# Eight-core adjacency attention, last stage: the spread of the wide maxima, the subtractions and the weight products of two outputs change places

**Trace summary.** How to read it: one execution, slowest core, us unless ns; L and a number is a source line. 1 busy time by engine, 2 the same in 40 slices (tenths; PEclk the granted TensorE clock), 3 DMA queues, 4 the chain that set the end, 5 groups by cost and what they waited for, 6 DMA issues and landing times.

```text
span 455.7 us, 10558 instructions; the slowest of 8 cores (453.1 to 455.7 us)
## 1 busy us (share of the span) xinstructions
PE 432.6 (95%) x4083; PEld 378.2 (83%) x4083; DVE 405.5 (89%) x953; ACT 357.1 (78%) x704; POOL 75.0 (16%) x131
## 2 busy tenths in 40 slices
PE   8788999778999999999999999999999999999986
PEld 8677988567888888888888888888888888988774
DVE  2798859899999999999999999999999994858985
ACT  1244789999998999889889898989899853648692
POOL 1136400023325221223010101011010000000000
DMA  7828400355867697767765655555646210830001
GB/s 214 247 61 113 68 2 2 46 78 76 117 112 105 105 145 132 102 109 108 116 101 89 106 94 106 90 107 79 119 72 122 37 47 25 234 91 1 2 1 37
DMA packets 38530, 41.24 MB, mean 90 GB/s; under 512 B 5680, under 2 KB 29392, under 8 KB 38480
## 3 DMA queue, kind: packets, MB, share of 16 engines
q0 software_dynamic: 16432, 24.93, 38.3%
q1 hardware_dynamic: 21280, 14.69, 11.6%
q10 hardware_dynamic: 768, 0.95, 0.7%
HBM read 61.65 MB, written 3.83 MB: 144 GB/s over the span
## 4 chain that ended last, share of the span: by engine, by line
PE 77%; DVE 10%; ACT 7%; DMA 3%; issue 1%; SPq 0%; DVEq 0%; ACTq 0%
PE acc L1275 30%; PE acc L1287 30%; PE acc L235 6%; DMA work<-in_x 3%; PE acc L1405 2%; ACT work L435 1%; ACT yv L561 1%; ACT work L555 1%; DVE work L804 1%; DVE yv L791 1%; PE turn L1178 1%; DVE stats L712 1%; PE acc L1353 1%; PE acc L1352 1%; PE acc L1348 1%
## 5 line engine op out<-in xcount | busy, mean ns | idle before, releaser
L1287 PE MATMUL acc<-yv,work 128*128 128x257 f16 x1352 | 169.3, 273 | 7.9 <-DVE work L750 6.2
L1275 PE MATMUL acc<-yv,work 128*128 128x258 f16 x1352 | 169.7, 273 | 0.0
L1287 PEld LDWEIGHTS acc<-yv,work 128*128 128x128 f16 x1352 | 130.5, 97 | 27.5 <-DVE work L750 7.6
L1275 PEld LDWEIGHTS acc<-yv,work 128*128 128x128 f16 x1352 | 130.8, 97 | 18.3
L435 ACT ACTIVATE work<-work,bcol 128x256 f32<-128x256 f32 x338 | 142.0, 502 | 5.1 <-DVE work L750 5.1
L804 DVE SCALAR_TENSOR_TENSOR work<-work 128x256 f32<-128x256 f32 (+3 forms) x181 | 116.4, 646 | 1.6 <-ACT work L435 1.6
L750 DVE SCALAR_TENSOR_TENSOR work<-work 128x1280 f16<-128x1280 f16 (+1 forms) x65 | 100.1, 1542 | 3.0 <-ACT work L476 3.0
L476 ACT ACTIVATE work<-work 128x1280 f16<-128x1280 f32 (+1 forms) x65 | 84.9, 1307 | 7.3 <-DVE work L804 6.9
L341 POOL DMA_DIRECT2D work<-in_strips x65 | 35.4, 545 | 244.7 <-PE acc L1287 220.8
L235 PE MATMUL acc<-whi,ht 128*128 128x256 f16 (+2 forms) x224 | 39.8, 274 | 6.3 <-DVE ht L738 4.6
L235 PE MATMUL acc<-wlo,ht 128*128 128x256 f16 (+2 forms) x112 | 30.6, 274 | 0.0
(11 more groups left out here) (168 smaller groups left out, 544.9 us busy)
## 6 DMA issues: line engine op xcount, KB each, us to landing
work<-in_strips POOLq DMA_DIRECT2D x52, 320.0 KB, 5.0
work<-in_strips POOLq DMA_DIRECT2D x13, 384.0 KB, 5.5
xin<-in_x SPq DMA_DIRECT2D x13, 256.0 KB, 3.0
work<-h_rows SPq DMA_DIRECT2D x2, 1536.0 KB, 12.6
work<-in_x SPq DMA_DIRECT2D x3, 768.0 KB, 15.1
mask<-in_strips POOLq DMA_DIRECT2D x13, 128.0 KB, 5.6
h_rows<-hparts SPq DMA_DIRECT2D x13, 128.0 KB, 1.8
mask<-in_strips POOLq DMA_DIRECT2D x13, 80.0 KB, 5.7
```

The source lines that it names most:

```text
L1275: nc.tensor.matmul(bank_a(i)[:, 0:D + 2], a_ring[:, k % AR, j - a, c], yv[:, j, (Y_HI, Y_LO)[q], :], start=(j == 0 and q == 0), stop=(j == ...
L1287: mm = nc.tensor.matmul(bank_w(i)[:, 0:D + 1], x_ring[:, k % XR, q, j - a, c], yv[:, j, (V_HI, V_CROSS)[q], 0:D + 1], start=(j == 0 and q ...
```

**Starting point.**

- time, median of 3 (lowest to highest): 458.21 us (458.16 to 458.72)
- the profiled execution: time: 457.53 us
- its span, slowest core: 455.7 us (cores 453.1 to 455.7)
- granted TensorE clock, share of full speed: 0.993 to 1.000
- busy over the span: TensorE, VectorE, ScalarE: 95%, 89%, 78%
- weighted products (L1405), 415 us to the end: 25.4 us in 208 products
- subtractions (L1050), same stretch: 9.2 us in 6
- low parts (L1057), same stretch: 12.5 us in 8
- exponentials (L555 and L561), same stretch: 10.3 and 12.1 us

**Reference program.**

```python
def reference(x, adj, ...):          # x 3327 x 256, adj 3327 x 3327 of zeros and ones
    h = jnp.maximum(_layernorm(x), 0.0)
    x = x + _L0_gnn_ref(h, adj, adj, ...)        # first attention layer, most of the time
    h = jnp.maximum(_layernorm(x), 0.0)
    x = x + _L1_gnn_ref(h, adj, ...)             # second one: the stage of the change
    return x

def _L1_gnn_ref(x, adj, weight, bias, node_w, edge_w):
    node_att = jax.nn.softmax(x @ node_w, axis=0)
    h = x @ edge_w
    e = jnp.where(adj > 0, h @ h.T, NEG_BIG)
    edge_att = jax.nn.softmax(e, axis=1)
    output = adj * (node_att * edge_att) @ (x @ weight)
    return output + bias
```

**Patch.** On TensorE the spread of the wide maxima comes directly behind their turn, the turn of the sum of the node exponentials goes ahead of the last score block, and the turns and the weight products of outputs 2 and 3 move behind the products that they stood ahead of. On VectorE the reduction of that sum goes ahead of the last maximum, the first two wide subtractions go ahead of the last narrow low part, the last subtraction and the low part of block 6 move forward, and the row updates of outputs 2 and 3 stand behind the low parts of outputs 0 and 1. On ScalarE the exponential of the node logits comes three score copies earlier, and block 6 goes ahead of the high parts of outputs 2 and 3.

```diff
--- before.py
+++ after.py
@@ -178,7 +178,7 @@
         x_loaded = [sem(f"x_loaded{n}") for n in range(len(X_PARTS))]
         xin_loaded = [sem(f"xin_loaded{b}") for b in range(2)]
         ident_ok, u_ok, w_amax, amax_mm = sem("ident_ok"), sem("u_ok"), sem("w_amax"), sem("amax_mm")
-        nmx_mm, z_mm = sem("nmx_mm"), sem("z_mm")
+        nmx_mm, z_mm, z_in = sem("nmx_mm"), sem("z_mm"), sem("z_in")
         w_pow2, w_hi, w_split = (sem(n) for n in ("w_pow2", "w_hi", "w_split"))
         dve, st_ok, norm_ok = sem("dve"), sem("st_ok"), sem("norm_ok")
         xn_ok, xt_mm, xt_hi, xt_lo = sem("xn_ok"), sem("xt_mm"), sem("xt_hi"), sem("xt_lo")
@@ -595,19 +595,18 @@
                     exponent(1)
                 if n == NARROW_END + 7:
                     exponent_high(2)
-                if n == NARROW_END + 8:
+                if n == NARROW_END + 5:
                     act.wait_ge(zneg_ok, 1)
                     nc.scalar.activation(nodes[:, :], nodes_raw, ACT.Exp, bias=zmax_all, scale=unsc[:, G_ND:G_ND + 1], accum_out=zsum).then_inc(zexp_ok, 1)
             exponent(2)
             maxima_in(0)
-            for e in range(3, 6):
+            for e in range(3, 7):
                 exponent_high(e)
                 exponent(e)
             out_high(2)
             out_high(3)
-            for e in range(6, 8):
-                exponent_high(e)
-                exponent(e)
+            exponent_high(7)
+            exponent(7)
             for i in OUTS[:2]:
                 act.wait_ge(ot_mm, OUTS.index(i) + 1)
                 nc.scalar.activation(ot[:, :, i * P:i * P + min(P, OWN - i * P)],
@@ -1093,13 +1092,14 @@
             exp_low(1)
             biggest(NARROW_END + 8)
             biggest(NARROW_END + 9)
+            vec.wait_ge(z_mm, 2)
+            v.tensor_reduce(zsum_all, tr[1][:, 3 * P:4 * P], X, ALU.add).then_inc(z_in, 1)
             biggest(WIDE_END)
             assert NARROW_END + 10 == WIDE_END
             fold(0, WIDE_END)
-            vec.wait_ge(z_mm, 2)
-            step(v.tensor_reduce(zsum_all, tr[1][:, 3 * P:4 * P], X, ALU.add))
+            negate(0)
+            vec.wait_ge(z_in, 1)
             step(v.reciprocal(zinv, zsum_all))
-            negate(0)
 
             vec.wait_ge(negm_ok, 2)
             free(v.tensor_scalar(keep[:, :], negm[:, :], 0.5 * MASKED, None, ALU.is_lt))
@@ -1131,27 +1131,27 @@
                 v.scalar_tensor_tensor(out=x1own[i][0:m], in0=F_BANKS[i][0:m, 0:D], scalar=keep[0:m, i:i + 1],
                                        in1=x1own[i][0:m], op0=ALU.mult, op1=ALU.add).then_inc(f_ok, 1)
 
-            exp_low(2)
             less_biggest(3)
             less_biggest(4)
+            exp_low(2)
             less_biggest(5)
             exp_low(3)
             less_biggest(6)
             exp_low(4)
+            less_biggest(7)
             out_norm(2)
             out_norm(3)
-            less_biggest(7)
             exp_low(5)
+            exp_low(6)
             out_low(2)
             out_low(3)
-            exp_low(6)
             exp_low(7)
-            out_rows(2)
-            out_rows(3)
             out_norm(0)
             out_norm(1)
             out_low(0)
             out_low(1)
+            out_rows(2)
+            out_rows(3)
             out_copy(0)
             out_copy(1)
             out_rows(0)
@@ -1388,6 +1388,10 @@
                 if n == NARROW_END + 4:
                     pe.wait_ge(zmax_in, 1)
                     nc.tensor.transpose(tr[0][:, 2 * P:3 * P], zmax.broadcast_to([P, P]), ident[:, :]).then_inc(z_mm, 1)
+                if n == WIDE_END:
+                    pe.wait_ge(zexp_ok, 1)
+                    pe.wait_ge(bc_ok, 1)
+                    nc.tensor.transpose(tr[1][:, 3 * P:4 * P], zsum.broadcast_to([P, P]), ident[:, :]).then_inc(z_mm, 1)
                 score(n)
 
             pe.wait_ge(rows_ones, 2)
@@ -1435,13 +1439,10 @@
                 split_product(F_BANKS[i][0:w, 0:D], turned(i, w), wcols(WT, D)).then_inc(f_mm, 1)
 
             both(0, 0)
-            pe.wait_ge(zexp_ok, 1)
-            pe.wait_ge(bc_ok, 1)
-            nc.tensor.transpose(tr[1][:, 3 * P:4 * P], zsum.broadcast_to([P, P]), ident[:, :]).then_inc(z_mm, 1)
             both(0, 1)
             max_turn(0)
+            max_spread(0)
             both(1, 0)
-            max_spread(0)
             both(1, 1)
             both(2, 0)
             both(2, 1)
@@ -1449,14 +1450,14 @@
             for e in range(3, 6):
                 both(e, 0)
                 both(e, 1)
+            both(6, 0)
+            both(6, 1)
+            both(7, 0)
             out_turn(2)
             out_turn(3)
-            both(6, 0)
-            both(6, 1)
+            both(7, 1)
             out_weight(2)
             out_weight(3)
-            both(7, 0)
-            both(7, 1)
             out_turn(0)
             out_turn(1)
             out_weight(0)
```

**Estimate beforehand.** The prediction took the chain of waits behind the last score product, over VectorE, ScalarE and TensorE to outputs 0 and 1, as the bound; 0.8 + 1.4 - 0.9 + 0, taken as 1.3 to 1.4 us off 458.2, gave 456.8 us (456.1 to 457.6).

**After the run.** About level: a run takes 0.38% less time than it did.

| | before | after |
|---|---|---|
| time, median of 13 runs each | 458.21 us | 456.64 us |
| ratio, 95% interval | | 0.9962 (0.9951 to 0.9973) |
| profiled execution: time | 457.53 us | 456.84 us |
| its span, slowest core | 455.7 us | 455.0 us |
| cores' spans, median of each die | 454.9 and 454.9 us | 453.6 and 453.8 us |

The changed kernel is faster by 0.38% (0.27% to 0.49%), 1.7 us of 458.2. One slow execution of each kernel is not in the ratio: 489.62 us before, and 500.77 us after, where the cores of one die had a granted clock of 0.874 to 0.907.

What follows compares the result with a forecast made beforehand.

Steps and rivals of the forecast that it cites:

- the front of the stage: Behind the turn of the wide maxima: spread about 1.0 us and first wide exponential about 1.3 us earlier, 0.8 us reaching the last wide products.
- 1.4 us earlier, if they fit there: On TensorE: weight products of outputs 2 and 3 (1.42 us) move into its wait for the division of outputs 0 and 1.
- The term for what comes back: On VectorE: row updates of outputs 2 and 3, about 0.45 us each, ahead of the first turned copy, cost 0.9 us.
- both brakes: At the start of the stage: VectorE's total work stays the same, and TensorE idles some 0.6 us behind the turn.
- The node sum: Ahead of the last score block: ScalarE and VectorE have room, TensorE does one turn either way, worth 0.
- The prediction's strongest way to a slower time: TensorE limits (0.6 us lost), weight products delay last turns 1.4 us, updates 0.9 us, against 1.4 gained: 459.7 us; slower at 0.04.

**Why the prediction was right, and where its terms were off.**

The prediction named 456.8 us, within 456.1 to 457.6, and 456.64 us was measured (ratio 0.9962, 0.9951 to 0.9973). Direction and total held; three of its four terms were mis-sized, and their errors nearly cancelled, so that the total came this close is in part luck. Its sum was 0.8 us from the front of the stage, plus 1.4 us from moving weight products behind the last weighted products, minus 0.9 us that row updates give back, plus nothing for the sum of the node exponentials: 1.3 us, taken as 1.3 to 1.4. Within the stage the last row update came 1.55 us earlier, counted from the negation of the narrow maxima, on all cores alike.

**Main cause: the weight products of outputs 2 and 3 left the chain.** They took 1.42 us between the weighted products that outputs 0 and 1 need (`PE acc L235 x12` in the chain of the kernel before), and now stand behind them. Putting them alone back into the changed kernel made the division of output 0 1.52 us and the last row update 0.94 us later. Moving them alone in the kernel before made these 1.53 and 0.95 us earlier. So the prediction's step "1.4 us earlier, if they fit there" held for the division, and the move is worth 0.95 of the 1.55 us net of what comes back.

**The term for what comes back was right in kind, wrong in size and in cause.** The prediction took the two row updates on VectorE at their full 0.45 us each, 0.9 us. The distance from the division of output 0 to the first turned copy grew by 0.60 us only, from 1.69 to 2.29 us. With the row updates put behind the turned copies in the changed kernel just 0.21 us came off; the other 0.39 us is TensorE, where the weight products of outputs 2 and 3 (1.42 us) don't quite fit into the gap ahead of the turn of output 0, in which TensorE had waited 0.96 us. This turn started 1.25 us behind the division before and 1.64 us behind it after. The row updates (449.61 to 450.46 us on VectorE) run while TensorE ends these products and turns output 0 (from 449.74 us), so most of their 0.85 us is covered. The prediction set "if they fit there" as a condition and priced only the case in which they don't fit at all. Instructions of one engine run in the order of the program, which is why work that is ready late, or is needed by nobody soon, costs when it stands ahead: in the trace of the changed kernel the copy starts at 450.39 us, right behind the two row updates that start at 449.61, though the turn that it copies began at 449.74 and takes about 0.4 us. The Trainium skill, page "TensorE: Matmul & The Clock Gate", section "Architectural detail: the array is 16× 32×32, not 1× 128×128", says that VectorE's queue is strictly first in, first out; these rows agree.

**The front was over-sized: 0.8 us predicted, 0.37 to 0.49 measured.** The front is the spread of the wide maxima directly behind their turn and the first two wide subtractions ahead of the narrow low part. The mechanism was seen: ScalarE's first wide exponential came 1.31 us earlier (1.3 predicted). But VectorE's work between this point and the low part of block 4 is the same in another order, and TensorE now idles 0.52 us ahead of the spread. TensorE began the products on block 4's low part even later, 31.12 us instead of 30.86, and was ahead only from block 5 on (34.04 instead of 34.33). With the front alone put back, the last row update came 0.37 us later; the front alone in the kernel before brought 0.49 us. TensorE's waits say the same: 1.30 us of waiting for the low parts of blocks 4 and 5 became 0.48, and 0.52 us of waiting for the negated maxima came in. The prediction had named both brakes, put 0.8 us on what passes them without a row for it, and so was too high by about a factor of two.

**The node sum was worth about 0.12 us, not 0.** The prediction let ScalarE and VectorE have room for it and counted "one turn either way". The wide negation starts 0.12 us earlier in every kernel that has this part (18.76 instead of 18.88 us). TensorE's turn accounts for less than half: ahead of the turn of the wide maxima it took 0.16 us between two groups of weighted products, and takes 0.11 us among the score products (rows at the end), so that the turn of the wide maxima starts at 18.28 instead of 18.33 us. The other 0.07 us lie between that turn and the negation. There VectorE had the reduction and the reciprocal of the node sum ahead of the negation, the reciprocal ending at 18.67 us, and now does neither in that place. No run moved this part alone, so these causes are argued from the rows, not shown. Two kernels in which TensorE doesn't wait for block 6 suggest that the 0.12 us reach the end: the one with the front alone, and the changed one with the weight products put back, which has the node sum and the order around block 6 besides. They are 0.11 us apart when TensorE begins on block 4's low part (31.23 and 31.12 us), and 0.12 us at the last row update (45.29 and 45.17).

**The order around block 6 was left out of the sum.** ScalarE does the exponentials of block 6 ahead of the high parts of outputs 2 and 3, VectorE the last subtraction ahead of their division and the low part of block 6 ahead of their low parts. Put back alone in the changed kernel it cost 0.20 us: the low part of block 6 ended at 37.05 instead of 35.97 us, later than TensorE had use for it (36.92).

Undone one at a time in the changed kernel, weight products 0.94, front 0.37 and block 6 0.20 us make 1.51 us; added alone to the kernel before, weight products 0.95 and front 0.49 us make 1.44 us. Either list with the 0.12 us of the node sum comes within 0.1 us of the 1.55 us, though the second has nothing for the order around block 6. The weight products are worth the same with and without the rest. The front is worth 0.49 us by itself and 0.37 in the changed kernel; by the traces the difference is a wait of TensorE for the low part of block 6, which the kernel before has and the changed kernel without the front hardly has. The order around block 6 by itself, and the turns of outputs 2 and 3 in their new place, were not run alone. The prediction's strongest way to a slower time, in which the weight products delay the turns of outputs 0 and 1 by their whole 1.4 us, didn't come about: the delay was 0.39 us.

**What to carry to other kernels.**

Work of a finished output that stands between the products of the last one can go into the gap in which the last output's division and split keep TensorE waiting: here it was worth its whole length (1.42 us) at the division, less what didn't fit the gap (0.39 us) and what its followers did on the next engine (0.21 us). Starting one engine's queue 1.3 us earlier passed on only 0.37 to 0.49 us here, so read the waits of the engine that ends the chain, not the start that moved. And where the spans of whole executions vary by 1 us and more, distances within the stage between two instructions of a core still show 0.1 us.

**What the runs showed of the hardware.**

The chain shows one turn of 128x128 float32 (the turn of the node sum) with two costs. In the kernel before, between two groups of weighted products in float16, its share is 0.25 us:

```profile
423.11 0.25 PE turn L1440
```

and in the chain of after, between two score products of 256 columns, 0.11 us, the spacing of those products themselves (`PE turn L1394` at 420.13 us). Most of this difference isn't the turn's. TensorE's timeline of before, then of after:

```profile
420.65 2.46 PE L1405 MATMUL acc<-work 128*128 128x257 f16 x20
423.05 0.32 PE L1440 MATMUL turn<-ident,cvec 128*128 128x128 f32 x1
423.20 2.47 PE L1405 MATMUL acc<-work 128*128 128x257 f16 x20
```

```profile
421.61 4.88 PE L1409 MATMUL acc<-work 128*128 128x257 f16 x40
426.42 0.44 PE L1363 MATMUL turn<-ident,work 128*128 128x128 f32 x2
```

L1363 is the turn of the wide maxima, which follows at once and starts at 425.62 us in the kernel before. The forty products with the turn of the sum among them took 425.62 - 420.65 = 4.97 us before, and without it 426.42 - 421.61 = 4.81 us after. So the turn took 0.16 us there, and 0.11 us among the score products.

The rest lies at the border between groups. The waits of TensorE's weight loads in the kernel before (415 us to the end) show it:

```profile
PEld acc L1405 <- issue: 2.1, 10, 0.2
PEld turn L1440 <- ACT nodes L600: 0.2, 1, 0.2
```

Ahead of ten weight loads of weighted products the queue of loads stood idle for 0.2 us each, with no wait that the view shows. It idled as long ahead of the load of the turn. So it isn't shown that ScalarE's node exponentials held this turn back, though the view names them.
